# Order of two low-part subtractions on VectorE in each attention head of a transformer layer

## The edit

In each turn of VectorE's loop over the heads, `out_low(j - 1)` is issued ahead of `low_o(j + 1)` (and of `copy_gates()` in turn 14) in place of after them. No instruction is added or removed.

```diff
@@ -973,12 +973,12 @@
                     for t in LAST_TILES:
                         last_inverse(t)
                     bound_gate(0)
+                if j > 0:
+                    out_low(j - 1)
                 if j + 1 < H:
                     low_o(j + 1)
                 if j == H - 2:
                     copy_gates()
-                if j > 0:
-                    out_low(j - 1)
                 if j + 2 == H - 1:
                     add_halves(H - 1)
             last_low(0)
```

## What the kernel has to compute

```python
# x (4, 512, 256); 16 heads of 128; 32 experts of width 96, top 8
h = layernorm(x) * (1 + ca) + sa
q, k, v = h @ wq, h @ wk, h @ wv             # per head
p = softmax(mask(rope(q) @ rope(k).T / 128)) # causal
x = x + ga * ((p @ v) @ wo)                  # summed over the heads
h = layernorm(x) * (1 + cb) + sb
x = x + gb * moe(h)                          # silu(h @ wg) * (h @ wu) @ wd, weighed
```

## Where the time went without the edit

| | |
|---|---|
| time, median of 3 runs | 210.78 us |
| time of the profiled execution | 211.32 us |
| its span, slowest core | 209.5 us |
| spans of all cores | 206.4 to 209.5 us |
| mean granted TensorE clock by core | 0.980 to 0.992 |
| PE busy | 195.4 us (93%) |
| DVE busy | 139.6 us (67%) |
| ACT busy | 140.2 us (67%) |
| POOL busy | 129.2 us (62%) |
| heads (turns 0 to 15) | about 30 to 138 us of the span |

### One profiled run, no edit

The page is one execution under the profiler, slowest core; times in us unless marked ns, Lnnn a source line. Parts: engine busy times, 40 slices in busy tenths (PEclk is TensorE's granted clock), DMA queues, the critical chain, the costliest instruction groups (busy, mean ns, idle before and its releaser), DMA issues.

```text
span 209.5 us, 3657 instructions; the slowest of 8 cores (206.4 to 209.5 us)
## 1 busy us (share of the span) xinstructions
PE 195.4 (93%) x1196; PEld 170.0 (81%) x1196; DVE 139.6 (67%) x325; ACT 140.2 (67%) x303; POOL 129.2 (62%) x80
## 2 busy tenths in 40 slices
PE   7299999989999999999999999987989999999993
PEld 2067778878898898789888899873979999999993
DVE  2569899766975677596668779578395535352654
ACT  3462677988798899768878978768346576574230
POOL 0056837898978999997679950007038877986000
PEclk9969999999999999999999999999699999999998
DMA  6999930899203006009400000000600663520001
GB/s 154 277 305 330 324 107 3 207 267 298 84 0 100 3 0 193 12 6 224 173 3 0 2 3 0 0 3 0 205 22 0 228 223 108 199 75 0 0 3 50
DMA packets 6498, 21.96 MB, mean 105 GB/s; under 512 B 848, under 2 KB 1360, under 8 KB 6480
## 3 DMA queue, kind: packets, MB, share of 16 engines
q1 hardware_dynamic: 6480, 21.73, 34.0%
HBM read 21.46 MB, written 0.26 MB: 104 GB/s over the span
## 4 chain that ended last, share of the span: by engine, by line
PE 53%; DVE 17%; POOL 12%; issue 8%; ACT 5%; DMA 4%; SPq 1%; DVEq 0%; ACTq 0%; POOLq 0%
PE PS L378 15%; PE PS L379 13%; PE PS L380 13%; POOL rot_lo L1117 4%; DMA id_f<-ident 4%; DVE sinx L902 3%; DVE sinx L901 3%; POOL rot_f L1144 3%; PE PS L455 3%; PE PS L579 3%; DVE o_lo L891 2%; PE PS L441 2%; POOL gu_lo L1117 2%; ACT prob L682 1%; POOL qk_lo L1117 1%
## 5 line engine op out<-in xcount | busy, mean ns | idle before, releaser
L1117 POOL TENSOR_TENSOR gu_lo<-raw_gu,gu_hi 128x768 fp32r<-128x768 f32 x16 | 29.5, 1860 | 23.5 <-ACT gu_hi L616 23.5
L1117 POOL TENSOR_TENSOR rot_lo<-rot_f,rot_hi 128x768 fp32r<-128x768 f32 x14 | 25.8, 1841 | 11.4 <-ACT rot_hi L616 11.4
L1144 POOL TENSOR_TENSOR rot_f<-cosx,sinx 128x768 f32<-128x768 f32 x14 | 28.0, 2000 | 3.8 <-DVE sinx L902 3.7
L1083 DVE SCALAR_TENSOR_TENSOR hv<-PS,w_tok,sil 128x96 f32<-128x96 f32 x56 | 13.9, 310 | 23.7 <-PE PS L380 23.7
L898 DVE TENSOR_TENSOR cosx<-PS,rope_sb 128x768 f32<-128x768 f32 x16 | 15.3, 957 | 18.4 <-PE PS L380 18.3
L682 ACT ACTIVATE prob<-PS,negmax 128x512 f32<-128x512 f32 (+1 forms) x32 | 18.3, 577 | 12.0 <-DVE negmax L909 11.9
L1117 POOL TENSOR_TENSOR qk_lo<-raw_qk,qk_hi 128x512 fp32r<-128x512 f32 x16 | 21.8, 1363 | 2.6 <-ACT qk_hi L616 2.5
L378 PE MATMUL PS<-h_hi,qk_hi 128*128 128x512 f32 (+1 forms) x64 | 22.1, 345 | 0.7 <-DVE sinx L902 0.4
L378 PE MATMUL PS<-gu_hi,h_hi 128*128 128x384 f32 x64 | 22.5, 352 | 0.1
L380 PE MATMUL PS<-gu_hi,h_lo 128*128 128x384 f32 x64 | 22.2, 346 | 0.0
L379 PE MATMUL PS<-gu_lo,h_hi 128*128 128x384 f32 x64 | 22.2, 346 | 0.0
(11 more groups left out here) (123 smaller groups left out, 564.8 us busy)
## 6 DMA issues: line engine op xcount, KB each, us to landing
raw_gu<-wgu SPq DMA_DIRECT2D x8, 768.0 KB, 6.8
raw_qk<-wqk SPq DMA_DIRECT2D x8, 512.0 KB, 4.8
raw_d<-wd SPq DMA_DIRECT2D x8, 384.0 KB, 6.0
raw_v<-wv SPq DMA_DIRECT2D x4, 512.0 KB, 9.8
raw_o<-wo SPq DMA_DIRECT2D x4, 512.0 KB, 10.1
wcols_sb<-wcols SPq DMA_DIRECT2D x2, 512.0 KB, 9.5
rope_sb<-rope SPq DMA_DIRECT2D x1, 768.0 KB, 10.8
xn<-x SPq DMA_DIRECT2D x2, 256.0 KB, 3.9
```

What stands on the lines that cost most here:

```text
L1083: last = nc.vector.scalar_tensor_tensor(hv[:, s % HV, cols], PS[:, BK_UP[s % 2], cols], w_tok[:, t, g * GE + e:g * GE + e + 1], sil[:, s % ...
L1117: return nc.gpsimd.tensor_tensor(dst, src, hi.bitcast(F32), ALU.subtract)
L1144: nc.gpsimd.tensor_tensor(rot_f[:, :], cosx[:, :], sinx[:, :], ALU.add).then_inc(rotated, 1)
```

## Timing with the edit

The edit saved 1.1% of the run time.

| | before | after |
|---|---|---|
| time, median of 20 runs each | 210.85 us | 208.90 us |
| ratio to before, 95% interval | | 0.989 (0.9866 to 0.9914) |
| time of the profiled execution | 211.32 us | 210.3 us |
| its span, slowest core | 209.5 us | 208.5 us |
| span of core 2 (clock 0.992 in both) | 207.5 us | 204.9 us |

The kernel is faster by 1.1%, about 2.3 us. The ratio leaves out four of the twenty runs of the kernel after (two of them near 230 us), in which the chip was in a slower state, while the medians take them in and differ by 1.95 us. In the profiled execution of the kernel after, core 1 had a lower clock than the rest (0.973) and took 3 us longer, so the traces are compared on core 2. The last row is the start of VectorE's `cosx` in one turn subtracted from that of the next: the length of one turn.

The account below looks back on a forecast made before the run. In the middle heads TensorE was taken to bound the kernel, in a loop with VectorE. 210.8 - 1.5 (wait) + 1.8 (blocked heads) + 0.2 (gate copy) = 211.3 us; predicted 211.2, range 209.7 to 213.2.

Parts of the forecast that it names:

- The mechanism of the gain: Middle heads: `ao_lo`, which releases TensorE's scores of tile 0, ends about one `o_lo` sooner; `o_lo` ends where `ao_lo` ended.
- The gain is at most 1.7 us, and I count 1.5: TensorE's wait for `ao_lo` before tile 0's scores, 1.7 us in five heads, is all that can be gained; 1.5 counted.
- `o_lo` seems to stand still while GpSimd runs a subtraction: VectorE's `o_lo`, SBUF alone, took 0.66 us, ending 0.29 after GpSimd's `qk_lo`; 0.43 where GpSimd was nearly done.
- I count three or four blocked heads: Moved `o_lo` starts after GpSimd's `rot_f` and ends near 115.0, row maximum 1.1 us late; three or four heads, 1.8 us.
- The price of a blocked turn, 0.5 us: Late row maximum against roughly 0.7 us of TensorE slack costs 0.4 and delays GpSimd's next input; 0.5 us per blocked head.
- "About 0.2 us" for the gate copy: In the last but one head `ao_lo` now also holds up the gate copy, costing about 0.2 us.
- its strongest alternative: `o_lo` wins against `rot_f`, nothing blocked, whole wait gained: 209.2 us; faster by over 0.5% was given 0.18.

## Review

### Why the prediction missed: the wait was undercounted, and `rot_f` blocked no turn

**What happened.** The kernel went from 210.85 to 208.90 us (ratio 0.989, 2.3 us less by it) because TensorE, before it scores tile 0, no longer waits for VectorE's second subtraction in each turn over the heads. The first one is now `ao_lo`, the low part of the attended values, which TensorE needs; the second is `o_lo`, the low part of the output weights, which it does not need yet. In one kernel TensorE was made to wait for the second subtraction again, and GpSimd's `rot_f` was held until `o_lo` had ended, so that it could not interfere: it took 210.71 us. With the hold alone the kernel took 209.2. So 1.5 of the 2.3 us are shown to be the wait. The rest was not separated. The traces say the same of the head stage, here from the `cosx` of turn 1 to that of turn 13: 84.8 to 84.9 us before on the eight cores, 84.4 to 84.5 with wait and hold, 82.9 to 83.0 with the hold alone, 82.2 to 82.3 after. Of the 2.5 to 2.7 us lost, 1.4 to 1.6 are shown to be the wait. The hold alone costs 0.7; if it costs as much beside the wait, 1.0 to 1.3 us of the loss are left open. Part of them may be a longer `o_lo` ahead of `ao_lo`: it took 0.67 and 0.65 us in turns 3 and 10 before, and 0.42 and 0.41 there with wait and hold, and these turns were 6.91 and 6.87 us long against 6.64 and 6.62. No run tests this by itself.

**The mechanism of the gain** (`ao_lo` releases the scores of tile 0, and comes one `o_lo` sooner): right.

**"The gain is at most 1.7 us, and I count 1.5": too small.** The head stage lost 2.65 us on core 2. 1.7 us was the wait that the matmul rows name, in five turns; these five turns became shorter by 0.82, 0.40, 0.41, 0.35 and 0.35 us, 2.3 in all. Three turns that show no wait on a matmul became shorter by 0.17, 0.12 and 0.10. In such a turn the first matmul of tile 0 started 0.38 us behind the last one of tile 1, and in one that shows 0.21 us of waiting 0.61, against 0.23 when nothing is waited for. The late turns were 6.63 and 6.87 us long by turns, and 6.52 all through afterwards. What bounds such a loop is read from the distance between two starts of one of its instructions, not from the waits.

**"`o_lo` seems to stand still while GpSimd runs a subtraction": right, and shown.** With `o_lo` put 0.4 us later it took 1.96 to 2.03 us in five turns, and the kernel 214.0 us. In the kernel as changed it ran into the end of `qk_lo` and took about 0.5 in nine turns and 0.81 in one. In two turns of the stretch that GpSimd fills it stood behind `qk_lo` or `rot_lo` for longer, 1.40 and 1.01 us in all, and those turns were as long as before. The Trainium skill, page "SBUF — State Buffer", section "Who interferes with whom", has the rule: a VectorE instruction with two inputs in SBUF contends with a GpSimd instruction that reads SBUF, and the one that starts first keeps the other out. By that rule, `ao_lo`, with one input in PSUM, goes free; the traces agree (0.41 to 0.43 us in every turn).

**"I count three or four blocked heads": the step that failed.** There were none: in turns 1 to 13 `rot_f` never blocked `o_lo`. The count laid the moved `o_lo` on the old trace, where it would have started after `qk_lo` had ended. But the two sides do not keep their old distance. From a row maximum through the exponentials, `rot_hi` and `rot_lo` to the end of the next turn's `qk_lo` it is 5.92 us before (106.50 to 112.42) and 5.94 after (98.29 to 104.23); `rot_f` starts 0.05 earlier, after 5.87 and 5.89. From the same row maximum `o_lo` started after 5.56 or 5.80 us before, by turns. One `ao_lo` (0.34 us) later that is 5.90 or 6.14, behind `rot_f`, as the prediction has it. But TensorE's turn shrank from 6.63 and 6.87 to 6.52, and `o_lo` started after 5.71 (98.29 to 104.00). In the late turns it starts at 97.47, 104.00, 110.52 and 117.05, and `qk_lo` ends 0.21 to 0.53 us later, at 97.70, 104.23, 110.73 and 117.58. `o_lo` is already next in line when GpSimd comes free, and `rot_f` waits behind it (2.03 to 2.04 us in place of 1.84). The faster loop made its own race safe, by about 0.2 us: where `o_lo` came 0.4 us later, it lost. Where TensorE was made to wait for `o_lo`, so that turn 1 took 6.78 us in place of 6.33, `rot_f` started 0.28 us ahead of `o_lo` in turn 2 and ahead of it in every turn up to 12.

**The price of a blocked turn, 0.5 us: too small as well.** With `o_lo` 0.4 us later, four of the five blocked turns made the loop 1.3 to 1.4 us longer; the fifth, in the stretch that GpSimd fills, cost nothing. The estimate took 0.7 us of slack off a row maximum that comes 1.1 us late. Behind a blocked `o_lo` the row maximum started 1.72 us after the first matmul of tile 0 (55.69 to 57.41), against 0.31 in the kernel as changed (97.98 to 98.29), 1.4 us later; a turn that grows by 1.3 to 1.4 leaves hardly any slack. The two errors on blocking work against each other: too many blocked turns, each too cheap.

**"About 0.2 us" for the gate copy in the last but one turn: nothing.** Against the last `cosx` the copy came 1.7 us later, and the row maximum of the last head's first tile 0.28, but the second one came 10.52 us after it in both kernels, and from that `cosx` to the end of the span it was 84.7 us both times.

**The sum.** With the wait at 2.65, no blocked turn and nothing for the gates, it is 208.2 us, for a measured 208.9. The forecast of 211.2 (209.7 to 213.2) had the loss cancel the gain; its strongest alternative, 209.2 with nothing blocked, was the case that came, and had been given too little. That its number is so near is partly luck, as it counts a gain of 1.7 us where the head stage lost 2.65.

### What to carry to other kernels

Order the instructions of an in-order engine by who waits for the result: what another engine needs this turn goes first, and what has two turns to spare goes behind it. When a change speeds up a loop, do not test its collisions on the old trace: work out how long each side's own loop takes, and shift them against each other by the difference. A race that is won by 0.2 us can be pinned with a semaphore, but look at the price in the trace: here the pin did not show in the time (ratio 0.9892 with it, 0.989 without), while the head stage was 0.7 us longer on every core.

### What the runs showed of the hardware

- A blocked pair can lock in. With TensorE waiting for `o_lo`, every turn up to 12 lost the race once one had: `rot_f` starts at 54.74, `o_lo` at 55.04 and ends at 56.85, and the turn grows from 6.5 to 8.0 us. GpSimd's chain does not grow: from the row maximum at 56.77 to the end of the next `qk_lo` (62.72) it is 5.95 us, and `o_lo` comes after 6.29 (63.06), again behind `rot_f` (62.77). The time was 221.55 us. Without that wait, and with `o_lo` 0.4 us later, blocked turns mostly alternated with free ones.
- A blocked VectorE instruction is drawn as busy for the whole of its wait: `o_lo` reads 1.80 to 2.03 us of "busy" for work that takes 0.41. A group's mean over its turns hides this; its least and greatest do not.
- After GpSimd's instruction ends, the blocked one needs 0.28 us more (55.35 + 1.85 to 55.50 + 1.98), and 0.28 or 0.29 in each case shown above.
